# Attention layer with experts: every score with its key on the partitions, and the blocks behind the queries added up in SBUF

### What is the reference?

```
s = q k^T                                  # per head, 1024 x 1024
s = s - s.mean(-1)
mad = abs(s).mean(-1) + 1e-6               # over ALL keys
s = s / mad * score_gain
r = max(where(causal, s, -1000), 0) ** 4   # causal keys only
att = r / (r.sum(-1) + 1e-6)
y = att v
```

### What does the change do?

The pieces, their sums and the transposes of these sums are gone. In diagonal steps the scores and u now cover all 512 queries (`LOW` still limits w, r and the products with V), so a diagonal unit gives the sum of u for queries ahead of its keys too. The blocks wholly behind the queries (keys 512 to 1023 with queries 0 to 511: four key blocks, four heads) are made as 16 "future" scores of 512 columns a quad; DVE adds max(s, 0) of the four key blocks up in an SBUF tile `UA`, and PE multiplies `UA` with the column of ones once a quad (`sum_of_u`). Each quad now does its second half of the queries first. The tables that place squares, scatters and expert stages are set anew.

```diff
-    STEPS = [(c, j) for c in range(CH) for j in range(TB) if P * j < HALF * (c + 1)]
+    STEPS = [(1, j) for j in range(TB)] + [(0, j) for j in range(TB // 2)]
+    FUTURE = [(j, p) for j in range(TB // 2, TB) for p in range(2)]
...
-    PLAN = ["AV", "AV", "VVAV", "AVVA", "V", "AV", "VV", "V", "V", "AV", "VVVA", "AVV"]
...
+    ORDER = ["cc", "cc", "cc", "fcc", "fcc", "fcc", "fcc", "fcc", "cc", "fcc", "fcc", "fcc"]
...
-    PER_STEP = 2
-    POOL_SQUARES = [(0, 1), (0,), (0,), (0, 1), (0, 1), (1,), (1,), (0,), (0,), (0,), (0,), (0, 1)]
-    POOL_EARLY = [(), (), (), (), (1,), (1,), (), (), (), (), (), ()]
+    SCATTER_AT = [6, 2, 0, 1, 3, 2, 1, 1, 2, 2, 3, 1]
+    POOL_SQUARES = [(0, 1), (1,), (1,), (1,), (1,), (0,), (0, 1), (), (0,), (0,), (1,), (0, 1)]
+    POOL_EARLY = [(), (), (0,), (), (), (0,), (1,), (), (), (), (), (0,)]
...
-        junk = {e: [tmp(f"junk_{e}{i}", [P, HALF], BF16) for i in range(2)] for e in "VA"}
+        UA = tmp("UA", [P, 4, HALF])
...
# ScalarE
-                    for m, e in PIECE_AT[n]:
-                        if e == "A":
-                            act.wait_ge(p_ready, m + 1)
...
-                                last = act.activation(junk["A"][k_th % 2][:, at:at + w], piece(m)[:, at:at + w], ACT.Relu,
-                                                      accum_out=msum[:, m // NP, g, col:col + 1])
...
-                    for k, g in enumerate(HEADS[n]) if not NARROW[n % NS] else ():
+                    for k, g in enumerate(HEADS):
                         act.wait_ge(s_ready, 4 * n + k + 1)
-                        act.activation(U[n % NU][:, g, 0:w], score(n, k), ACT.Relu).then_inc(u_ready, 1)
-                    for k, g in enumerate(HEADS[n][0:2]) if NARROW[n % NS] else ():
-                        act.wait_ge(s_ready, 4 * n + k + 3)
-                        act.activation(U[n % NU][:, g::2, 0:w], score_pair(n, k), ACT.Relu).then_inc(u_ready, 2)
+                        act.activation(U[n % NU][:, g, :], score(n, k), ACT.Relu).then_inc(u_ready, 1)
...
# TensorE
             def average(n, p, of_u):
-                q, (c, j), lo = n // NS, STEPS[n % NS], LOW[n % NS]
+                q, (c, j), lo = n // NS, STEPS[n % NS], 0 if of_u else LOW[n % NS]
...
-                                     (U if of_u else W)[n % NU][:, g, 0:HALF - lo],
+                                     (U if of_u else W)[n % NU][:, g, lo:HALF],
...
+            def sum_of_u():
+
+                for g in range(4):
+                    last = pe.matmul(acc[32 * g:32 * g + VW, :], usel[:, :], UA[:, g, :], start=False, stop=True, skip_group_check=True)
+                return last
...
+                    for is_future, p in PAIRS[n]:
+                        for r in range(2):
+                            if is_future:
+                                g = 2 * FUTURE[p % NF][1] + r
+                                wait_bank(pe, "future", 2 * p + r)
+                                pe.matmul(future(2 * p + r), KS[par][in_rows[r], g // 2, P * FUTURE[p % NF][0]:P * (FUTURE[p % NF][0] + 1)],
+                                          QS[par][in_rows[r], g // 2, 0:HALF], start=True, stop=True).then_inc(f_ready, 1)
+                            else:
+                                wait_bank(pe, "score", 4 * n + 2 * p + r)
+                                pe.matmul(score(n, 2 * p + r), KS[par][in_rows[r], p, P * j:P * (j + 1)],
+                                          QS[par][in_rows[r], p, HALF * c:HALF * (c + 1)], start=True, stop=True).then_inc(s_ready, 1)
...
+                if y >= 0 and y % NS == SUM_AT:
+                    pe.wait_ge(ua_done, 2 * NF * (y // NS + 1))
+                    sum_of_u().then_inc(ua_used, 1)
...
# VectorE
-                for m, e in PIECE_AT[n]:
-                    if e == "V":
...
-                            last = vec.tensor_scalar(junk["V"][k_th % 2][:, at:at + w], piece(m)[:, at:at + w], 0.0, None,
-                                                     ALU.max, ALU.add, accum_out=msum[:, m // NP, g, col:col + 1])
...
+                        if is_future:
+                            some = UA[:, 2 * FUTURE[p % NF][1] + r, :]
+                            vec.wait_ge(f_ready, 2 * p + r + 1)
+                            if p % NF < 2:
+                                vec.tensor_scalar(some, future(2 * p + r), 0.0, None, ALU.max).then_inc(ua_done, 1)
+                            else:
+                                vec.scalar_tensor_tensor(some, future(2 * p + r), 0.0, some, ALU.max, ALU.add).then_inc(ua_done, 1)
+                        else:
+                            k = 2 * p + r
+                            vec.wait_ge(u_ready, 4 * n + k + 1)
+                            vec.scalar_tensor_tensor(W[n % NU][:, k, lo:HALF], score(n, k)[:, lo:HALF], 0.0,
+                                                     U[n % NU][:, k, lo:HALF], ALU.max, ALU.mult).then_inc(w_done, 1)
```

More of the change, by code:

```diff
@@ L53, in layer_kernel @@
     CH = T // HALF
-    STEPS = [(c, j) for c in range(CH) for j in range(TB) if P * j < HALF * (c + 1)]
+    STEPS = [(1, j) for j in range(TB)] + [(0, j) for j in range(TB // 2)]
+    FUTURE = [(j, p) for j in range(TB // 2, TB) for p in range(2)]
     NS = len(STEPS)
-    LOW = [max(0, P * j - HALF * c) for c, j in STEPS]
+    assert sorted(STEPS) == [(c, j) for c in range(CH) for j in range(TB) if P * j < HALF * (c + 1)]
     DIAG = [P * j >= HALF * c for c, j in STEPS]
-    NARROW = [2 * (HALF - lo) <= HALF for lo in LOW]
+    LOW = [P * j - HALF * c if DIAG[k] else 0 for k, (c, j) in enumerate(STEPS)]
     ENDS = [max(k for k in range(NS) if STEPS[k][0] == c) for c in range(CH)]
+    TURN = sorted(range(CH), key=lambda c: ENDS[c])
     ALL = NQ * NS
+    LATE = ALL - NS
+    HEADS = (0, 1, 2, 3)
     MASKS = [0]
@@ L91, in layer_kernel @@
[L91 to L95, removed]
-    for n in range(ALL):
-        for e in plan(n):
-            PIECE_AT[n].append((len(PIECE_COUNT) - 1, e))
-            PIECE_COUNT.append({k: v + (k == e) for k, v in PIECE_COUNT[-1].items()})
@@ L100, in layer_kernel @@
-    assert len(PIECE_COUNT) - 1 == NP * NQ
-    PIECE_ENGINE = [e for of_n in PIECE_AT for _, e in of_n]
-    HEADS = [(1, 0, 3, 2) if (PIECE_AT[n][-1][0] % 2 == 0) else (0, 1, 2, 3) for n in range(ALL)]
-    SCATTERS = TOPK * NT
-    PER_STEP = 2
-    POOL_SQUARES = [(0, 1), (0,), (0,), (0, 1), (0, 1), (1,), (1,), (0,), (0,), (0,), (0,), (0, 1)]
-    POOL_EARLY = [(), (), (), (), (1,), (1,), (), (), (), (), (), ()]
-    POOL_LATE = [(0,), (0,), (1,), (0, 1), (0, 1), (0,), (1,), (), (0,), (0,), (1,), (1,)]
@@ L108, in layer_kernel @@
-    by_pool = lambda n, p: p in (POOL_EARLY if n * PER_STEP < SCATTERS else POOL_SQUARES if n < LATE else POOL_LATE)[n % NS]
+    ORDER = ["cc", "cc", "cc", "fcc", "fcc", "fcc", "fcc", "fcc", "cc", "fcc", "fcc", "fcc"]
+    NF, futures = len(FUTURE), 0
+    PAIRS = [[] for _ in range(ALL)]
+    for n in range(ALL):
+        scores = 0
+        for what in ORDER[n % NS]:
+            PAIRS[n].append((what == "f", futures if what == "f" else scores))
+            futures += what == "f"
+            scores += what != "f"
@@ new lines, in layer_kernel @@
+    assert futures == NF * NQ
+    SUM_AT = max(STEPS.index((0, 0)), max(k for k in range(NS) if "f" in ORDER[k]))
+    assert ENDS[0] >= SUM_AT
+    SCATTERS = TOPK * NT
+    SCATTER_AT = [6, 2, 0, 1, 3, 2, 1, 1, 2, 2, 3, 1]
+    FIRST = [0]
+    while FIRST[-1] < SCATTERS:
+        FIRST.append(min(SCATTERS, FIRST[-1] + SCATTER_AT[(len(FIRST) - 1) % NS]))
+    SCATTER_END = len(FIRST) - 1
+    POOL_SQUARES = [(0, 1), (1,), (1,), (1,), (1,), (0,), (0, 1), (), (0,), (0,), (1,), (0, 1)]
+    POOL_EARLY = [(), (), (0,), (), (), (0,), (1,), (), (), (), (), (0,)]
@@ L109, in layer_kernel @@
+    POOL_LATE = [(1,), (0, 1), (1,), (0,), (), (), (0,), (0,), (0,), (0,), (0, 1), ()]
+    by_pool = lambda n, p: p in (POOL_EARLY if n < SCATTER_END else POOL_SQUARES if n < LATE else POOL_LATE)[n % NS]
     NU, AVLAG = 4, 2
@@ L117, in layer_kernel @@
         TURNS += [("tx", p)] + [("m", i) for i in tiles_of(p)] + [("ga", p), ("gb", p), ("my", p)]
-    FFN_FROM, FFN_TO = SCATTERS // PER_STEP + 3, ALL - 15
-    WITHOUT = [38, 39, 43, 47, 51, 59, 67, 71, 74, 75, 81, 83, 91, 95, 103, 106, 107, 110, 111, 117, 119, 127, 130, 131, 134, 135, 139, 143, 155, 167, 175]
-    TWICE = [42, 49, 86, 94, 100, 122, 138, 149]
+    FFN_FROM, FFN_TO = SCATTER_END + 3, ALL - 15
+    WITHOUT = [42, 54, 61, 67, 79, 84, 85, 91, 95, 102, 103, 108, 109, 114, 115, 120, 127, 133, 144, 155, 166, 168, 175]
+    TWICE = []
     FFN_AT, STEP_OF, left = [[] for _ in range(ALL + AVLAG + 2)], {}, list(TURNS)
@@ L129, in layer_kernel @@
     ROWS, BACK_AT, due = -1, [[] for _ in range(ALL)], []
-    ROOM = [0, 0, 2, 1, 1, 0, 2, 0, 2, 1, 0, 1]
+    ROOM = [1, 1, 1, 1, 1, 1, 1, 0, 1, 2, 1, 1]
     for n in range(ALL):
@@ L138, in layer_kernel @@
     SIDE = [4 * NS * (b + 1) for b in range(NE)]
-    BIAS_FROM = SCATTERS // PER_STEP + 6
```

(121 more changed lines are left out.)

29 lines of the change are left out of this document (7 added, 22 removed).

### What did one profiled run look like?

One profiled execution on the slowest core, in us unless ns is written; L12 is line 12 of the kernel. 1 busy time (PEld: TensorE's weight loads), 2 busy tenths in 40 slices (PEclk: granted clock), 3 DMA queues, 4 the chain that ended last, 5 costly groups with the idle time before them and its releaser, 6 DMA issues.

```text
span 788.9 us, 17943 instructions
## 1 busy us (share of the span) xinstructions
PE 728.0 (92%) x5853; PEld 339.1 (43%) x5853; DVE 674.6 (86%) x1962; ACT 632.4 (80%) x1374; POOL 586.0 (74%) x594
## 2 busy tenths in 40 slices
PE   7878797788999999999999999999999999998995
PEld 6632121223445454444545435453535555452225
DVE  7669898889889889898888898889988888889982
ACT  3777988879888878888888878888888887788870
POOL 4015778676998979697878888787978879698770
PEclk9997989789999999999999999999999999999798
DMA  9876122166244534232533434152234523320388
GB/s 262 282 209 220 38 70 67 33 163 178 37 120 148 146 91 101 77 111 72 152 102 112 118 111 124 26 155 99 47 116 136 154 86 99 106 66 22 76 107 169
DMA packets 58350, 90.86 MB, mean 115 GB/s; under 512 B 8961, under 2 KB 41345, under 8 KB 58257
## 3 DMA queue, kind: packets, MB, share of 16 engines
q1 hardware_dynamic: 43200, 75.21, 33.8%
q0 software_dynamic: 10784, 12.53, 7.0%
q10 hardware_dynamic: 4272, 1.98, 0.9%
HBM read 61.29 MB, written 28.06 MB: 113 GB/s over the span
## 4 chain that ended last, share of the span: by engine, by line
PE 53%; ACT 14%; POOL 13%; DVE 11%; issue 6%; DMA 2%; another core or an unknown queue 0%; DVEq 0%; SPq 0%; ACTq 0%; POOLq 0%
PE bank L996 21%; ACT U L848 7%; POOL W L693 7%; PE bank L1031 6%; DVE W L1342 6%; PE bank L1072 5%; PE bank L1011 5%; PE bank L1081 5%; PE bank L1036 4%; ACT W L869 3%; POOL W L682 2%; DVE junk_V L1334 2%; POOL weighted_y L657 2%; PE bank L920 2%; POOL sorted_x L632 2%
## 5 line engine op out<-in xcount | busy, mean ns | idle before, releaser
L1342 DVE SCALAR_TENSOR_TENSOR W<-bank,U 128x512 f32<-128x512 f32 (+1 forms) x512 | 300.7, 649 | 24.2 <-ACT U L848 18.7
L693 POOL TENSOR_TENSOR W<-W 128x1024 f32<-128x1024 f32 (+3 forms) x216 | 304.0, 1420 | 21.6 <-DVE W L1342 10.4
L996 PE MATMUL bank<-W,VS 128*10 128x512 f32 (+3 forms) x1536 | 299.7, 512 | 19.4 <-ACT W L869 8.0
L996 PE MATMUL bank<-U,usel 128*10 128x512 f32 (+3 forms) x1536 | 296.2, 510 | 0.0
L848 ACT ACTIVATE U<-bank 128x512 f32<-128x512 f32 (+1 forms) x512 | 251.5, 591 | 32.3 <-PE bank L1081 24.7
L1334 DVE TENSOR_SCALAR_CACHE_REDUCE junk_V<-bank 128x128 bf16<-128x128 f32 (+3 forms) x493 | 220.7, 493 | 50.4 <-PE bank L1072 40.6
L869 ACT ACTIVATE W<-W 128x1024 f32<-128x1024 f32 (+3 forms) x168 | 148.1, 904 | 8.5 <-POOL W L682 7.3
L682 POOL TENSOR_SCALAR_AFFINE_SELECT W<-W 128x512 f32<-128x512 f32 x127 | 81.5, 641 | 83.9 <-DVE W L1342 49.2
L1081 PE MATMUL bank<-QS,KS 48*128 48x512 bf16 (+3 forms) x768 | 133.7, 333 | 9.8 <-DVE W L1342 6.8
L840 ACT ACTIVATE junk_A<-bank 128x512 bf16<-128x512 f32 (+2 forms) x147 | 82.1, 563 | 55.6 <-PE bank L1072 46.6
L1072 PE MATMUL bank<-KS,QS 48*128 48x512 bf16 (+3 forms) x640 | 95.1, 327 | 6.3 <-DVE junk_V L1334 3.7
(11 more groups left out here) (166 smaller groups left out, 666.5 us busy)
## 6 DMA issues: line engine op xcount, KB each, us to landing
wb<-in_experts SPq DMA_DIRECT2D x39, 707.0 KB
qk_parts<-parts SPq DMA_DIRECT2D x8, 768.0 KB, 6.0
KS<-qk_parts SPq DMA_DIRECT2D x192, 32.0 KB
QS<-qk_parts SPq DMA_DIRECT2D x192, 32.0 KB
xt_all<-sorted_x SPq DMA_DIRECT2D x39, 130.0 KB
sorted_x<-xt_all SPq DMA_DIRECT2D x3, 1300.0 KB, 12.1
xn_row<-weighted_y POOLq DMA_DIRECT2D x6, 512.0 KB, 6.5
v_stationary<-vb SPq DMA_DIRECT2D x4, 640.0 KB, 5.0
```

Source lines behind the costliest of these rows:

```text
L693: pool.tensor_tensor(some, some, some, ALU.mult).then_inc(r_ready[n % NU], 1)
L996: last = pe.matmul(acc[32 * g:32 * g + VW, lo:HALF], usel[:, :] if of_u else VS[q % 2][:, j, :, g], (U if of_u else W)[n % NU][:, g, 0:HAL ...
L1342: vec.scalar_tensor_tensor(W[n % NU][:, g, 0:w], score(n, k), 0.0, U[n % NU][:, g, 0:w], ALU.max, ALU.mult).then_inc(w_done, 1)
```

### What were the times without the change?

| what | value |
|---|---|
| time, median of 3 runs | 781.68 us (781.03 to 782.5) |
| span of the profiled execution | 788.9 us |
| PE busy | 728.0 us (92%) |
| DVE busy | 674.6 us (86%) |
| ACT busy | 632.4 us (80%) |
| POOL busy | 586.0 us (74%) |
| chain that ended last, by engine | PE 53%, ACT 14%, POOL 13%, DVE 11% |

### What did the forecast say?

TensorE was taken to set the pace beside the expert stages: about 3 us a quad net over 10.2 quads is 30 us, less perhaps 6 from smaller waits; 782 + 24 gives about 805 us, range 788 to 821 us.

### Faster or slower?

New time over old: 1.0228, so slower.

| kernel | median us (lowest to highest) | ratio to before, 95% interval |
|---|---|---|
| before | 781.36 (780.52 to 782.5, 4 runs) | |
| after | 799.0 (798.42 to 799.37, 4 runs) | 1.0228 (1.0215 to 1.0242) |

What follows compares the result with a forecast made beforehand.

Steps and rivals of the forecast that it cites:

- The price of a column: Products with u on TensorE: 8,192 more columns a quad, at 1.84 us for 4,096, cost 3.4 to 3.7 us a quad.
- Fewer score products: Score matmuls on TensorE: equal columns in 64 instead of 88 instructions a quad, estimated to save 0.5 us a quad.
- The slack: Stretch from 240 to 705 us: smaller waits of TensorE give back perhaps 6 of the 30 us added.
- 10.2 quads: Stretch from 240 to 705 us, where TensorE paces: it holds 10.2 quads, each about 3 us longer, 30 us.
- VectorE's relief lies beside the path: Expert stretch: VectorE loses about 5 us a quad, as 19 pieces become 16 futures, without shortening the time.
- The way to the other side: Steps: VectorE's 143.52 us really pace, its 5 us come back in part, near 770 us; faster by over 0.2%: 0.13.
- ScalarE stays level: ScalarE per quad: 48 full u against 40 partly narrower add 6.7 us; nine pieces less take off about as much.
- Early quads nothing, the end 2 us less: Early quads, paced also by ScalarE and GpSimd: no change expected; the end loses the piece sums, about 2 us.

### Why was the prediction right, and which term was too small?

**The main cause.** In the middle of the kernel, PE paces, and the change gives it more to do: in diagonal steps the products of u with the column of ones run over all 512 columns, and the sum tile `UA` is multiplied once a quad, 8,192 more columns a quad. Taking all but 128 of these columns out of the kernel after, and nothing else, brings 799.0 us down to 779.04; adding them alone to the kernel before, from the second quad on, brings 779.85 (its time beside that run) up to 801.29. What else the change does is then worth some 1 to 2 us in its favour, by either way of counting; that is not clear of the spread of the runs.

**The price of a column: right.** Forecast were 3.4 to 3.7 us a quad for the added columns, from one step in which all eight products have 512 columns (1.84 us for 4,096 columns; a product is two records in the profile). The products with the column of ones kept PE busy for 157.74 us in nine quads of the middle before, and for 188.58 us after, with those of UA among them:

```profile
core 0: us, PE busy (x) PEld busy (x) DVE busy (x), PEclk, DMA share, GB/s
241.80:645.50 403.70, 157.74 (x864) 33.05 (x864) 0.00 (x0) 1.00 0.39 109
...
236.10:653.50 417.40, 188.58 (x936) 35.76 (x936) 0.00 (x0) 1.00 0.37 103
```

That is 3.4 us more a quad. The products of w with V run beside them and add hardly any time of their own: both together kept PE busy for 159.72 us before. The price could have been worse, since W's products are now narrower than U's beside them, but the timeline of PE in the kernel after shows no loss:

```profile
444.12 0.51 PE L935 MATMUL bank<-W,VS 128*10 128x384 f32 x2
444.13 0.61 PE L935 MATMUL bank<-U,usel 128*10 128x512 f32 x2
...
445.75 0.61 PE L1015 MATMUL bank<-QS,KS 48*128 48x512 bf16 x4
```

From 444.12 to 445.75 are 1.63 us for four products of 384 and four of 512 columns, 0.45 ns a column as in the step with 512 columns throughout. The Trainium skill, page "TensorEngine Tiling (Array Packing)", section "Key Properties", says that tiles of the array work independently and can run weight loads and matmuls in parallel. For matmuls this case agrees: the products of two heads with V and those of two other heads with the column of ones, which write other strips of the output, start 0.01 us apart and last 0.51 and 0.61 us.

**Fewer score products: right in kind, half the size.** Equal columns in 64 instead of 88 instructions a quad were to save 0.5 us, an estimate for which no row was given. The busy time of scores and pieces over nine quads:

```profile
core 0: us, PE busy (x) PEld busy (x), PEclk, DMA share, GB/s
241.80:645.50 403.70, 91.48 (x794) 35.44 (x792) 1.00 0.39 109
...
236.10:653.50 417.40, 83.79 (x578) 20.27 (x576) 1.00 0.37 103
...
235.80:658.40 422.60, 86.65 (x794) 33.84 (x792) 1.00 0.37 104
...
234.80:637.70 402.90, 89.87 (x580) 22.57 (x576) 1.00 0.38 106
```

The first two are the kernels before and after, 0.85 us a quad apart. The third is the kernel before with the added columns, the fourth the kernel after without them. Compared at equal products of u, the fewer instructions save 0.2 us (first and fourth) to 0.3 us a quad (third and second). The larger part, 0.5 to 0.7 us a quad, comes with the added columns: the score matmuls then overlap more, since in the kernel before and its copy with added columns the number and the median duration of their records (354 and 333 ns, on the two score lines) are the same.

**The slack: the term that was too small.** The prediction let 3 us a quad come out in 10.2 quads, 30 us, and had "smaller waits of TensorE give back perhaps 6", or 0.6 a quad. In the nine middle quads only 1.5 us a quad came out (403.7 to 417.4 us). Per quad: 3.4 for the products, less 0.85 for the scores, less 0.84 of idle time (9.24 us in nine quads became 1.70), less about 0.2 that is left over and fits more overlap between groups of matmuls. So of the 3.4 us, idle time took 0.84 and closer score matmuls some 0.5, beside the fewer instructions; over 10.2 quads the forecast is 8 to 9 us too high by this. Adding the same 8,192 columns to the kernel after a second time lengthened a quad by 3.2 us: with 0.2 us of idle time left a quad, nearly the full price was paid.

The total is off by 6 us only (805 forecast, 799.0 measured), since some 2 us came in outside the middle, where the forecast had nothing and, at the end, 2 us less. (Those 2 us were named but not put into the sum: 782 + 30 - 6 - 2 is 804.) That the two errors go against each other is luck.

A PE that is busy for 97.7% of the time (394.46 of 403.70 us) had thus still room for a good third of the added work: with the columns alone added to the kernel before, 2.1 of 3.4 us a quad came out. The Trainium skill, page "Perfetto Trace Analysis", section "Identifying the Most-Contended Engine", says that the busy share of matmuls is not a good measure of how close to roofline a kernel is, because pipelined matmuls look smaller in the trace. Here that share did not tell how much PE could still take in, though in the other direction: PE looked fuller than it was. The Trainium skill names there the busy share of weight loads, beside the operations done against the peak, as better for judging headroom; here the share of weight loads fell from 48.8% (196.93 of 403.70 us) to 45.8% (191.25 of 417.40) while PE became the tighter limit, so it did not point at PE. What told the limit were the waits of the other engines for PE, and the time that PE itself waited for them.

**VectorE's relief lies beside the path: right.** DVE was to lose about 5 us a quad; in busy time it lost 2.3 (359.88 to 339.28 us in nine quads), as records of before overlap. Either way it bought little: with the additions into UA cut to a quarter of their columns DVE lost 3.6 us a quad more, and the kernel took 799.36 us. The way to the other side, that VectorE really set the pace and its relief brings the time near 770 us, is excluded by this and by the kernel before with the columns alone, which got slower with VectorE's work unchanged.

**ScalarE stays level: nearly.** Its busy time rose by 1.3 us a quad (337.41 to 349.34 in nine). With its u written narrow the kernel after took 795.99 us, so this width is worth up to 3 us.

**Early quads nothing, the end 2 us less: not settled exactly.** Between the kernel after and the one with the added columns taken out again, 1.3 us of the difference lie ahead of the end of the fourth quad (236.1 and 234.8 us), 14.5 in the nine quads and 4.1 behind them (144.0 and 139.9 us). So the early quads cost little, as forecast, and the late ones pay. With the same columns added to the kernel after a second time, the first four quads took 12.1 us longer (248.2 against 236.1 us), or 3.0 a quad. The tail behind the last evacuation of the sums' bank was 15.5 us after (from 782.0) and 16.3 us in the kernel before with columns added (from 784.3): the missing piece sums saved some 0.8 us there, by one trace each.

The prediction left the granted clock out, and it was higher where PE had more work. From 60 to 240 us, where the clock is at 1.2 instead of 2.4 GHz at times, the kernel before, the kernel after with the columns taken out, and the kernel after show:

```profile
core 0: us, PE busy (x) PEld busy (x) DVE busy (x) ACT busy (x) POOL busy (x), PEclk, DMA share, GB/s
60.00:240.00 180.00, 155.55 (x1217) 51.79 (x1218) 158.30 (x458) 155.26 (x317) 134.23 (x134) 0.89 0.35 101
...
60.00:240.00 180.00, 155.22 (x1215) 51.52 (x1216) 149.18 (x289) 167.13 (x304) 142.74 (x142) 0.92 0.37 111
...
60.00:240.00 180.00, 160.81 (x1208) 53.44 (x1202) 147.53 (x283) 166.01 (x303) 143.12 (x143) 0.94 0.36 109
```

Over whole executions the clock was 0.956 to 0.969 for the kernel before (13 runs) and 0.976 to 0.986 with the columns added, 0.985 to 0.989 for the kernel after and 0.963 to 0.974 with them taken out. Among the 13 executions of the kernel before a higher clock goes with a shorter time: 777.89 us at 0.967, 782.49 us at 0.958. So a part of what the columns cost outside the middle may have come back as clock; how much, no run separates.

### What carries over to other kernels?

Count what a change adds on the engine that paces, in the price of one of its steps, before counting what it takes off the others: here 2,000 instructions and 41 us of VectorE's time less bought some 2 us at most, against 20 us for 8,192 columns a quad on TensorE. An engine busy for 98% can still have slack that takes up part of a first addition (here 1.3 to 1.7 of some 3.4 us a quad); look for it in its idle time and in groups whose busy time is longer than the same work elsewhere. Expect less of it for the next addition: here that cost 3.2 of 3.4 us. Taking the suspected cost out of the new kernel and putting it alone into the old one, both, is what settled the cause of this change of many parts.

### What did the runs show of the hardware?

Eight f32 products with ten output rows each, four heads in four strips of the output, ran at 0.45 ns a column over all of them, whether their widths were equal (1.84 us for 4,096 columns) or 384 beside 512 (1.63 us for 3,584). The same score matmuls, 794 records of the same median durations, kept PE busy for 91.48 us in nine quads of the kernel before and for 86.65 us when PE had more other work: they overlapped more, so the busy time of a group can hold slack although its single records keep their length. And more work for PE went with a higher granted clock: adding the columns alone to the kernel before raised its mean over an execution from between 0.956 and 0.969 to between 0.976 and 0.986.
